# Crossing from layer 0 to layer 1: weight loads into place, other buffers, one merged order

### What does this kernel compute?

```python
x = x + tanh(g_xattn[0]) * L0_xattn(_layernorm(x), ctx)    # rmsnorm(q), rmsnorm(k), softmax, @ Wo
x = x + tanh(g_ffn[0])   * L0_ffn(_layernorm(x))           # silu(up) * gate, ternary weights
x = x + tanh(g_xattn[1]) * L1_xattn(_layernorm(x), ctx)    # axial rope on q and k, 32 heads of 8
x = x + tanh(g_ffn[1])   * L1_ffn(_layernorm(x))           # top 2 of 8 experts, silu(g) * u
```

### Which lines change?

Layer 1's raw weights are loaded straight into the place of layer 0's (W1raw and Woraw, which share the low part's memory), each chunk once layer 0's last reader of that place is done; high and low parts are split there. The staging buffer, free after layer 0's ternary weights, holds layer 1's buffers (queries and keys, stacks, their turned forms). The scores of batch 0 that only serve the maximum go to two other PSUM banks. Steps B and B+1 become one function, `between_layers`, with one order for each engine. Layer 1's norm, turn and inputs of batch 0 stand in layer 0's last step. Chunks 0 and 1 get their high part and chunk 0 its low part there; VectorE splits chunks 3 to 6 in the first step of layer 1's loop.

```diff
-        QT = sb("QT", [P, 2, BANK])
-        KTr = sb("KTr", [P, 2, BANK])
+        QKT = sb("QKT", [P, 4, BANK])
+        QT, KTr = QKT[:, 0:2, :], QKT[:, 2:4, :]
...
+        front = stage[:, :, :].rearrange("p s n -> p (s n)")
+        qk, rot = (front[:, n * BANK:(n + 1) * BANK] for n in range(2))
...
+        H2 = QKT[:, :, :].rearrange("p m n -> p (m n)")[:, 0:F2]
...
+        def max_banks(b):
+
+            return (m1, m2) if is_step(b, 0) else s_banks
...
         def layer1_chunk(n):
 
-            src = stage[:, (CHUNKS + n) % 2, :]
             if n <= EX // 2:
...
-                return w1h[:, a:a + size], w1l[:, a:a + size], src[:, 0:size]
+                return (w[:, a:a + size] for w in (w1h, w1l, w1raw))
...
+            def load1(n):
+
+                _, _, s = layer1_chunk(n)
+                done = chunk_in[n]
+                if n <= EX // 2:
+                    e.wait_ge(v_proj, SLOTS - (3, 2, 1, 1, 0)[n])
+                else:
+                    e.wait_ge(w_done, SLOTS - (2, 1)[n - 1 - EX // 2])
...
-                elif c >= CHUNKS + 2:
-                    e.wait_ge(stage_lo, c - 2 - CHUNKS + 1)
...
-            for i in range(B - 1, B + 2):
-                step(i, i < B, i <= B, True, False)
+            step(B - 1, True, True, False)
...
# ScalarE, between_layers
+                c_save(0)
+                exponentials(i - 1, 3)
+                out_hi(i - 1, 2)
+                tanh_up(i - 2, 1)
+                hidden_hi(i - 2, 0)
+                c_stack(0)
+                split_hi(i, B, 2)
+                t1k_save(0)
...
# VectorE, layer 1's loop
+                split_lo(i, 1, 3)
                 if prv:
                     hidden(i - 1, 0)
                 if nxt:
                     c_norm(i + 1)
+                    ctx_lo(i + 1)
+                split_lo(i, 1, 4)
...
# TensorE, between_layers
+                c_project(0)
+                scores(i - 1, 3)
+                values(i - 1, 2)
+                out_project(i - 1, 1)
+                up(i - 2, 1)
+                gate(i - 2, 1)
+                turn_hidden(i - 2, 0)
+                out_project(i - 1, 2)
+                turn_p(i - 1, 3)
+                t1(0)
+                turn_hidden(i - 2, 1)
+                values(i - 1, 3)
+                score_group(0, 0)
+                score_group(0, 1)
+                out_project(i - 1, 3)
+                ffn_down(i - 2)
...
+                up(i - 1, 0)
+                gate(i - 1, 0)
+                score_group(0, 6)
+                score_group(0, 7)
+                up(i - 1, 1)
+                t2(0)
+                gate(i - 1, 1)
+                turn_hidden(i - 1, 0)
+                c_turn(1)
+                shifted_group(0, 0)
+                shifted_group(0, 1)
+                turn_hidden(i - 1, 1)
...
+                ffn_down(i - 1)
...
+                logits(0)
+                t2(1)
```

More of the change, by code:

```diff
@@ L213, in build @@
         waits_passed = sem("waits_passed")
-        w1h, w1l = (w[:, :, :, :].rearrange("p g m n -> p (g m n)") for w in (W1h, W1l))
-        woh, wol = (w[:, :, :].rearrange("p t n -> p (t n)") for w in (Woh, Wol))
+        w1h, w1l, w1raw = (w[:, :, :, :].rearrange("p g m n -> p (g m n)") for w in (W1h, W1l, W1raw))
+        woh, wol, woraw = (w[:, :, :].rearrange("p t n -> p (t n)") for w in (Woh, Wol, Woraw))
         at = 0
@@ L236, in build, with turned_bank @@
         E2 = V
[L237 to L247, removed]
+        front = stage[:, :, :].rearrange("p s n -> p (s n)")
+        qk, rot = (front[:, n * BANK:(n + 1) * BANK] for n in range(2))
+        SQ, SK = (front[:, n * BANK:(n + 1) * BANK].bitcast(F16).rearrange("p (h s d) -> p h s d", h=H1, s=4)
+                  for n in (2, 3))
+        QT1, KT1, QT2 = (front[:, n * BANK:(n + 1) * BANK].bitcast(F16).rearrange("p (t q) -> p t q", q=P)
+                         for n in (4, 5, 6))
+        On = front[:, 7 * BANK:7 * BANK + D]
+        Va = (Qs[:, :, :].rearrange("p h d -> p (h d)").rearrange("p (h c) -> p h c", c=32), Vb[:, :, :])
+        OvT = (PT[:, :], Pr[:, :, :].rearrange("p h d -> p (h d)"))
+        H2 = QKT[:, :, :].rearrange("p m n -> p (m n)")[:, 0:F2]
         m1, m2, g_bank, sb_bank, m3, u_bank, sa_bank, ov_bank = bank
         s_banks = (sa_bank, sb_bank)
+        def turned_bank(b):
+            return tk_bank if is_step(b, 0) else m1
+        def max_banks(b):
+            return (m1, m2) if is_step(b, 0) else s_banks
         SG = 2 * HG
@@ L301, in batches @@
             for i in range(3):
-                step(i, True, i > 0, i > 1, True)
+                step(i, i > 0, i > 1, True)
             with e.Fori(3, B - 1) as i:
-                step(i, True, True, True, True)
-            for i in range(B - 1, B + 2):
-                step(i, i < B, i <= B, True, False)
+                step(i, True, True, True)
+            step(B - 1, True, True, False)
         def steps(e, step):
@@ L392, in _ @@
             load(TERN + 2)
-            for c in range(CHUNKS, CHUNKS + L1_CHUNKS):
-                load(c)
+            for n in range(L1_CHUNKS):
+                load1(n)
             def store(i, cur, prv, nxt):
@@ L507, in layer0_step, with ready_layer1 @@
[L507 to L510, removed]
+            def ready_layer1():
+                for k in range(EX):
+                    e.memset(iota8[:, k:k + 1], float(k)).then_inc(consts, 1)
+                e.wait_ge(sign_done, 6)
+                e.memset(SQ[:, :, 3, :], 0.0).then_inc(consts, 1)
+                e.memset(SK[:, :, 3, 3:D1], 0.0).then_inc(consts, 1)
+                e.memset(SK[:, :, 3, 0:3], -64.0).then_inc(consts, 1)
+                e.wait_ge(tq_done, SLOTS)
+                for half in range(2):
+                    e.memset(Va[half][:, :, D1:D1 + 1], 1.0).then_inc(consts, 1)
+                    e.memset(Va[half][:, :, D1 + 1:32], 0.0).then_inc(consts, 1)
@@ L511, in layer0_step @@
+            def layer0_step(i, prv, old, nxt):
+                rms_q(i, 0)
+                rms_k(i, 0)
                 if prv:
                     normalise(i - 1, 3)
[L513 to L523, removed]
+                split_lo0(i, 2)
+                rms_q(i, 1)
+                rms_k(i, 1)
+                normalise(i, 0)
+                split_lo0(i, 3)
@@ L524, in layer0_step @@
                 if nxt:
                     ln_a(i + 1)
[L526 to L530, removed]
+                else:
+                    ln_c(0)
+                rms_q(i, 2)
+                rms_k(i, 2)
+                normalise(i, 1)
+                split_lo0(i, 4)
                 if prv:
                     ln_f(i - 1)
-                if cur:
-                    rms_q(i, 3)
@@ L535, in layer0_step @@
[L535 to L544, removed]
-            batches(e, layer0_step)
+                rms_q(i, 3)
+                rms_k(i, 3)
+                normalise(i, 2)
+                split_lo0(i, 5)
+            batches(e, layer0_step)
@@ L548, in layer1_step @@
+            add_bias(0)
+            normalise(B - 1, 3)
+            ready_layer1()
+            ln_c(1)
+            add_bias(1)
+            ln_f(B - 1)
+            ln_d(0)
+            weights(0)
             def layer1_step(i, cur, prv, nxt):
@@ L666, in ffn_in_hi, with split_hi @@
                 e.activation(xfT[:, 0, :], tk_bank[:, 0:D], ACT.Copy).then_inc(ft_hi, 1)
[L668 to L677, removed]
+            def split_hi(b, at, n):
+                if is_step(b, at):
+                    layer1_ready(e, n)
+                    hi, _, src = layer1_chunk(n)
                     e.activation(hi, src, ACT.Copy).then_inc(stage_hi, 1)
             def c_ctx(b):
+                if is_step(b, 0):
+                    e.wait_ge(v_proj, SLOTS)
                 wait_ge(e, qkv_done, b)
@@ L731, in ov_save @@
                 wait_ge(e, back_done, 2 * b + half - 1)
-                if is_step(b, 0) and half == 0:
-                    e.wait_ge(ht_done, 2 * B)
-                e.activation(OvT[:, half, :], ov_bank[:, :], ACT.Copy).then_inc(ov_saved, 1)
+                e.activation(OvT[half], ov_bank[:, :], ACT.Copy).then_inc(ov_saved, 1)
             def ot2_save(b):
@@ L765, in ht_hi2, with layer0_step @@
                 e.activation(HT2[0][:, a * P:z * P], m3[:, 0:(z - a) * P], ACT.Copy).then_inc(h2t_hi, 1)
[L766 to L771, removed]
+            def layer0_step(i, prv, old, nxt):
+                square_q(i, 0)
+                split_hi0(i, 1, 0)
+                square_k(i, 0)
+                split_hi0(i, 1, 1)
@@ L789, in layer0_step @@
+                split_hi0(i, 2, 0)
+                save_kt(i, 0)
                 if old:
                     tanh_up(i - 2, 1)
[L791 to L800, removed]
+                split_hi0(i, 2, 1)
@@ L801, in layer0_step @@
                 if old:
                     hidden_hi(i - 2, 0)
[L803 to L807, removed]
+                square_q(i, 1)
+                square_k(i, 1)
```

(255 more changed lines are left out.)

381 lines of the change are left out of this document (91 added, 290 removed).

### Where does the old version spend its time?

How to read it: one execution, slowest core, us unless ns; L and a number is a source line. 1 busy time by engine, 2 the same in 40 slices (tenths; PEclk the granted TensorE clock), 3 DMA queues, 4 the chain that set the end, 5 groups by cost and what they waited for, 6 DMA issues and landing times.

```text
span 668.0 us, 11922 instructions
## 1 busy us (share of the span) xinstructions
PE 579.7 (87%) x4254; PEld 479.8 (72%) x4254; DVE 465.2 (70%) x988; ACT 293.5 (44%) x558; POOL 170.3 (26%) x303
## 2 busy tenths in 40 slices
PE   3778798999999999999877845899999999999887
PEld 2567686888888888887765534577767777777687
DVE  3698888878787887879776446384848485757554
ACT  4665444454554544556341542433434343434322
POOL 3664333334433443343330002001010101010100
PEclk9788899999999999999987755597979797969799
DMA  8901201000000000000010131000000000000000
GB/s 290 315 1 37 75 1 45 1 1 1 0 0 0 0 0 0 0 1 0 2 44 1 38 97 40 1 1 9 1 9 1 9 1 9 1 9 2 8 7 11
DMA packets 17053, 17.92 MB, mean 27 GB/s; under 512 B 2800, under 2 KB 14192, under 8 KB 17008
## 3 DMA queue, kind: packets, MB, share of 16 engines
q1 hardware_dynamic: 16576, 16.73, 8.0%
q10 hardware_dynamic: 432, 0.59, 0.3%
HBM read 16.27 MB, written 1.05 MB: 26 GB/s over the span
## 4 chain that ended last, share of the span: by engine, by line
PE 51%; DVE 27%; issue 9%; POOL 6%; ACT 4%; DMA 2%; SPq 0%; DVEq 0%; POOLq 0%; ACTq 0%
PE bank L1556 9%; PE bank L1562 9%; PE bank L1557 8%; PE bank L1558 8%; DVE Mx L1214 5%; PE bank L1656 4%; POOL rs L454 4%; PE bank L1826 3%; PE bank L1809 3%; PE bank L1687 2%; PE bank L1623 2%; DVE Ks L1077 2%; PE bank L1634 1%; DVE ss L1045 1%; PE bank L1779 1%
## 5 line engine op out<-in xcount | busy, mean ns | idle before, releaser
L454 POOL TENSOR_TENSOR rs<-rs,neg_half 128x4 f32<-128x4 f32 x64 | 65.5, 1023 | 5.0
L421 POOL TENSOR_TENSOR var<-mv,eps 128x1 f32<-128x1 f32 x32 | 6.1, 190 | 228.0 <-DVE mv L1267 194.2
L1556 PE MATMUL bank<-W1h,xfT 128*128 128x352 f32 (+1 forms) x144 | 57.2, 397 | 1.2 <-DVE stage L1314 0.6
L725 ACT ACTIVATE V<-bank 128x512 f32<-128x512 f32 x64 | 38.2, 601 | 40.1 <-PE bank L1809 39.6
L1557 PE MATMUL bank<-W1l,xfT 128*128 128x352 f32 (+1 forms) x144 | 51.5, 358 | 0.0
L1558 PE MATMUL bank<-W1h,xfT 128*128 128x352 f32 (+1 forms) x144 | 51.4, 357 | 0.0
L464 POOL TENSOR_TENSOR Pr<-Pr,rinv 128x512 f32<-128x512 f32 x32 | 34.3, 1072 | 62.9 <-DVE rinv L1092 62.9
L635 ACT ACTIVATE Pr<-Pr 128x512 f32<-128x512 f32 x32 | 20.2, 632 | 61.4 <-DVE Pr L1067 61.4
L1214 DVE TENSOR_REDUCE Mx<-bank 128x4 f32<-128x512 f32 x64 | 42.0, 682 | 6.9 <-PE bank L1796 6.9
L452 POOL TENSOR_TENSOR rs<-ss,p_eps 128x4 f32<-128x4 f32 x64 | 12.8, 199 | 115.1 <-DVE ss L1045 115.1
L1306 DVE SCALAR_TENSOR_TENSOR stage<-stage,bank 128x352 f32<-128x352 f32 x32 | 16.5, 515 | 36.7 <-ACT stage L758 36.7
(11 more groups left out here) (208 smaller groups left out, 1720.5 us busy)
## 6 DMA issues: line engine op xcount, KB each, us to landing
W1raw<-in_Wq SPq DMA_DIRECT2D x8, 256.0 KB, 5.8
Woraw<-in_Wo SPq DMA_DIRECT2D x4, 512.0 KB
stage<-in_e_gate SPq DMA_DIRECT2D x8, 176.0 KB
stage<-in_e_up SPq DMA_DIRECT2D x8, 176.0 KB
stage<-in_WuT SPq DMA_DIRECT2D x1, 1024.0 KB
stage<-in_WgT SPq DMA_DIRECT2D x1, 1024.0 KB
stage<-in_WdT SPq DMA_DIRECT2D x1, 1024.0 KB
out_x<-X SPq DMA_DIRECT2D x8, 128.0 KB, 1.7
```

Source lines behind the costliest of these rows:

```text
L454: e.tensor_tensor(rs[:, cols], rs[:, cols], neg_half[:, cols], ALU.pow).then_inc(rs_done, 1)
L725: e.activation(E2[:, j % 4, :], s_banks[j % 2][:, :], ACT.Exp, scale=float(D1) ** -0.5)\
L1556: e.matmul(out, lh, rh, start=start, stop=False)
```

### How fast was the old version?

| | us |
|---|---|
| median of 3 runs | 666.69 (657.36 to 668.79) |
| the profiled execution's own time | 670.05 |
| its span in the profile | 668.0 |
| TensorE matmul busy | 579.7 (87%) |
| VectorE busy | 465.2 (70%) |
| ScalarE busy | 293.5 (44%) |
| GpSimd busy | 170.3 (26%) |

### What did the forecast say?

The prediction took dependency chains and waits, with no engine full, to set the pace where the layers meet. It summed 666.7 - 18 (two steps) - 8 (batch 0's projection) = 640.7 us, forecasting 641 us, between 626 and 655.

### Faster or slower?

Change in run time: -3.2%.

The changed kernel takes 640.98 us (median of 4, 640.07 to 642.39) where the kernel before took 667.74 us beside it (median of 4, 657.36 to 670.33): a ratio of 0.968, 95% interval 0.962 to 0.974. The ratio counts only the executions within 1.5% of the fastest of their kernel (here 657.36 and 666.69 us before, all four after); the two medians as they stand give 0.960. Its profiled execution took 640.07 us, with a span of 638.2 us.

What follows compares the result with a forecast made beforehand.

Steps and rivals of the forecast that it cites:

- 25.9 us are lost in two steps, 18 come back: Crossing of the layers: two steps between second turns exceed the settled 33.1 us by 25.9 us; 18 us expected back.
- Batch 0's projection goes first, 8 us: Start of the crossing: batch 0's projection, before behind 3.17 us of feed-forward matmuls, comes first; estimated gain 8 us.
- The waits for weights go: Second step of the crossing: waits for arriving expert weights, such as 4.19 us at 412.19 us, should go; splits stay.
- The clock lifts from 0.50: Crossing: more steady work should lift TensorE's granted clock from 0.50; no time was given for it.
- The forecast way to the slower side: Merged stretch: layer 0's softmax waits hold layer 1's chain, moved splits delay the first expert step some 8 us: 675 us; slower 0.04.

### Why the prediction came out right, and which of its steps did not

It said 641 us between 626 and 655, and 640.98 us was measured. The way and the place of most of the gain were foreseen, but that the total agrees so closely is luck: of its two terms one was too small and the other came to 1.4 us at most where it was counted, and the two errors cancelled.

**The main cause of the gain.** Loading layer 1's expert weights and splitting them (a high part on ScalarE, a low part on VectorE) stood on the path where the two layers meet and no longer does, and the chains of the two layers now overlap. With the weights neither loaded nor split the old kernel took 648.1 us instead of 666.9, so their handling cost 18.8 us; in the changed kernel leaving them out makes no difference that stands out of the scatter (643.0 us, executions from 635.3 to 661.4, against 641.0). The two distances between the second turns of batches 0, 1 and 2 (a second turn is eight transposes on TensorE behind the score maxima of a batch) show the shares: together 92.1 us before, 82.9 us with early loads and moved buffers alone, 77.3 us with the splits also moved to where ScalarE and VectorE have time, 68.3 us with the merged order of the chains and other PSUM banks for the maxima. That is 9.2 + 5.6 + 9.0 = 23.8 us. The times agree: early loads and moved buffers alone brought the median from 666.9 to 656.1 us, 10.8 us (7 to 20 by its interval), and kernels that end behind the crossing gave 5.3 us for the moved splits (449.5 to 444.25 us) and 7.6 us for the merged order with the banks (444.25 to 436.6 us), 23.7 us in all. The whole gain is not known more closely than that: 26.8 us between the medians of 667.7 and 641.0, 17 to 25 us by the interval of the ratio, because the executions of the kernel before went from 654.6 to 683.7 us.

**"25.9 us are lost in two steps, 18 come back": mis-sized.** The prediction compared the two steps with the 33.1 us that a batch takes in layer 1's settled loop, and gave back 18 of the excess of 25.9 us. The steps fell from 46.6 and 45.5 us to 31.9 and 36.4 us, so 23.8 us came back. The reserve of 7.9 us was kept because moved splits would crowd VectorE in layer 1's first loop step and because the merged orders would wait on each other. VectorE is indeed busy 28.0 us of 36.4 there, but without any expert weights that step was 34.7 us in the merged order (at a granted clock of 0.84 there, against 0.88) and 32.9 us in the old one (at 0.92): by these two the crowding costs some 2 to 4 us, not 8.

**"Batch 0's projection goes first, 8 us": the step that failed.** Batch 0's projection and, behind it, its rotary positions did begin earlier (the latter at 336.77 us instead of 345.56, 8.8 us), yet its second turn came at 360.08 instead of 361.51 us: 1.4 us, of which 0.7 us were there already at layer 0's residual at 319 us, ahead of the crossing. Even that is not clear of the scatter: the changed kernel cut short, which has the same program up to there, reached it at 361.58 us, and the traces of the old order have it between 358.4 and 363.5 us. So nothing of the 8 us came where it was counted. Layer 0's last feed-forward was merged in between, and each engine works through its program in order: now layer 0's down projection (1.88 us) stands between the second and the third score group, and up and gate (2.14 us) between the sixth and the seventh. The maxima of batch 0's eight score groups, which ran nearly back to back before (355.05 to 360.33 us), therefore stretch from 347.36 to 358.90 us. First and last rows of VectorE's timeline, of the kernel before and of the kernel after:

```profile
355.05 3.75 DVE L1214 TENSOR_REDUCE Mx<-bank 128x4 f32<-128x512 f32 x6
...
359.05 1.28 DVE L1214 TENSOR_REDUCE Mx<-bank 128x4 f32<-128x512 f32 x2
```

```profile
347.36 1.28 DVE L1199 TENSOR_REDUCE Mx<-bank 128x4 f32<-128x512 f32 x2
...
357.00 0.69 DVE L1199 TENSOR_REDUCE Mx<-bank 128x4 f32<-128x512 f32 x1 [1.96 <-PE bank L1782]
...
358.21 0.69 DVE L1199 TENSOR_REDUCE Mx<-bank 128x4 f32<-128x512 f32 x1
```

What the early start bought shows elsewhere. Layer 0's last residual comes 7.1 us earlier, as VectorE's timeline shows, of the kernel after and of the kernel before:

```profile
371.57 0.48 DVE L1112 SCALAR_TENSOR_TENSOR X<-bank,ffn_scale,X 128x256 f32<-128x256 f32 x1
```

```profile
378.68 0.48 DVE L1130 SCALAR_TENSOR_TENSOR X<-bank,ffn_scale,X 128x256 f32<-128x256 f32 x1 [4.54 <-PE bank L1687]
```

Less of that work is left for the first of the two steps, and that step fell to 31.9 us, below the 33.1 us of the settled loop: with the splits already moved, the merged order with the banks shortened it from 41.3 us and left the next as it was (36.0 and 36.4 us). The gain was counted too low in one place and too high in the other: 18 + 8 = 26 forecast, 23.8 + 1.4 = 25.2 in the two profiles.

**"The waits for weights go": right.** The waits of 4.3 and 4.5 us for DMA on ScalarE are gone in the kernel after, and also with early loads and moved buffers alone.

**"The clock lifts from 0.50": right, but no term of the sum.** The granted clock of the two steps went from 0.65 and 0.69 to 0.82 and 0.88. Matmuls added in the waits of the old kernel lifted it there to 0.85 without a gain that shows in the median (667.4 against 666.9 us), so the clock makes the loss by waits larger and is not its cause; the added matmuls took 6.8 us of the chain of waits and the two steps still lost 4.3 us, so by an estimate from these two numbers the clock may carry up to 11 us of what the shorter waits bring. The settled loop's 4.3 us in the profiled execution were not forecast either; they go with its clock (0.91 instead of 0.88), and no run shows whether the change brought that.

**The forecast way to the slower side,** that the merged orders hold each other up, did not happen as a loss, but on a smaller scale it is what the rows above show: batch 0's maxima wait behind layer 0's last feed-forward, and the early start gains 1.4 us at most.

### What carries over to other kernels?

Where two phases of a kernel meet, mark one event per batch on both sides, compare its spacing with the settled spacing, and forecast the excess as a whole: work that is moved out of one step shows up as a shorter neighbour. Data that is fetched early is only half of the matter; the conversion of that data must also be placed where its engine has time, which here was worth 5.3 us beside some 10 us of the early fetch. When the effect in question is as small as the drift of a long settled part, cut that part off and time the rest: the executions of a whole kernel here spread over 2 to 27 us, those of a short one over 1 to 6 us.

### What did the runs show of the hardware?

One core alone, with the same program, does not repeat its time: the span of the kernel before was 654.9 us at a mean granted clock of 0.930 and 665.0 us at 0.910 in two of its executions. The five settled steps of layer 1 ran 165.0 us at 0.91 and 169.3 us at 0.88. Between 390 and 400 us the old crossing had TensorE busy 5.56 of 10 us and was granted 0.50, that is 1.2 of 2.4 GHz; where added matmuls kept it busy 42.45 of 50 us, from 380 to 430 us, the mean was 0.86. The Trainium skill, page "TensorE: Matmul & The Clock Gate", section on the clock gate in Part 1, says that the throttled clock is the default and that activity releases it; these windows agree with it. What was not expected is that filling TensorE's idle time with useless work, in a kernel bound by waits, brought no gain in the median (667.4 against 666.9 us): the two steps lost 4.3 us, while the added matmuls took 6.8 us of the chain of waits.
